# Thirteen instead of seven source columns gathered row by row, part of the rows from ScalarE's queue

**Trace summary.** One profiled execution on the slowest core, in us unless ns is written; L12 is line 12 of the kernel. 1 busy time (PEld: TensorE's weight loads), 2 busy tenths in 40 slices (PEclk: granted clock), 3 DMA queues, 4 the chain that ended last, 5 costly groups with the idle time before them and its releaser, 6 DMA issues. The chain is left out here.

```text
span 738.6 us, 17566 instructions
## 1 busy us (share of the span) xinstructions
PE 690.7 (94%) x4440; PEld 579.8 (79%) x4521; DVE 685.3 (93%) x1505; ACT 652.7 (88%) x1429; POOL 557.0 (75%) x590
## 2 busy tenths in 40 slices
PE   1999999999999999999999999999999999999940
PEld 1788888888888888888888888888888888888830
DVE  4799999999999999999999999999999999999960
ACT  1699999999999999999999999999999999999970
POOL 6777777777777777777777777777777777777776
PEclk9999999999999999999999999999999999999995
DMA  6755675766666655665675665575576566563422
GB/s 157 250 181 172 210 252 182 233 223 223 212 206 216 227 196 182 232 228 177 217 245 177 228 233 179 200 254 188 178 255 208 197 227 215 177 225 113 163 105 95
DMA packets 43030, 148.43 MB, mean 201 GB/s; under 512 B 15264, under 2 KB 17986, under 8 KB 30387
## 3 DMA queue, kind: packets, MB, share of 16 engines
q1 hardware_dynamic: 22289, 110.87, 41.1%
q0 software_dynamic: 18528, 36.42, 18.2%
q10 hardware_dynamic: 2112, 0.01, 0.2%
HBM read 84.71 MB, written 64.30 MB: 202 GB/s over the span
## 5 line engine op out<-in xcount | busy, mean ns | idle before, releaser
L588 ACT ACTIVATE node_z<-node_z,shift,scale 128x128 f32<-128x128 f32 x735 | 303.4, 489 | 0.0
L916 POOL DMA_INDIRECT out<-edge_z,out_t x196 | 191.6, 978 | 59.8 <-issue 58.6
L890 POOL DMA_INDIRECT dst_x<-in_x,dst_t x187 | 176.7, 945 | 57.0 <-issue 54.9
L890 POOL DMA_INDIRECT src_x<-in_x,src_t x180 | 171.4, 952 | 54.9 <-issue 51.5
L457 PEld LDWEIGHTS out_ps<-w_out,node_u 128*128 128x128 f32 x1568 | 206.7, 192 | 6.8 <-ACT node_u L570 0.7
L457 PE MATMUL out_ps<-w_out,node_u 128*128 128x128 f32 x1568 | 206.8, 275 | 4.1 <-ACT node_u L570 0.2
L694 DVE BATCH_NORM_STATS2 stats<-node_z 128x6 f32<-128x256 f32 x392 | 149.7, 424 | 1.8
L673 DVE TENSOR_TENSOR node_xT<-turned_ps,node_xT 128x512 fp32r<-128x512 f32 x196 | 134.4, 686 | 8.5 <-ACT node_xT L562 2.0
L570 ACT ACTIVATE node_u<-pre_ps,b_u 128x512 f32<-128x512 f32 x196 | 134.2, 685 | 3.1 <-PE pre_ps L425 2.9
L689 DVE TENSOR_TENSOR node_z<-out_ps,node_x 128x512 f32<-128x512 f32 x196 | 133.1, 679 | 1.7 <-PE out_ps L457 1.6
L562 ACT ACTIVATE node_xT<-turned_ps 128x512 fp32r<-128x512 f32 x196 | 115.1, 587 | 7.2 <-PE turned_ps L417 7.2
(11 more groups left out here) (95 smaller groups left out, 965.3 us busy)
## 6 DMA issues: line engine op xcount, KB each, us to landing
node_x<-in_x SPq DMA_DIRECT2D x49, 1024.0 KB
out<-node_z SPq DMA_DIRECT2D x48, 1024.0 KB, 4.1
src_x<-in_x SPq DMA_DIRECT2D x936, 0.5 KB
same<-goes_on SPq DMA_DIRECT2D x24, 256.0 KB
out<-edge_z,out_t POOLq DMA_INDIRECT x196
dst_x<-in_x,dst_t POOLq DMA_INDIRECT x187
src_x<-in_x,src_t POOLq DMA_INDIRECT x180
out<-node_z SPq DMA_DIRECT2D x1, 832.0 KB
```

Source lines behind the costliest of these rows:

```text
L588: scaled = act.activation(z, z, ACT.Identity, bias=shift[:, t % 2, b:b + 1], scale=scale[:, t % 2, b:b + 1])
L890: pool.indirect_dma_start(to[:, j, :], None, x[:, :], bass.IndirectOffsetOnAxis(ap=index[:, c + j:c + j + 1], axis=0)).then_inc(done, 16)
L916: pool.indirect_dma_start(out[:, :], bass.IndirectOffsetOnAxis(ap=index[:, j:j + 1], axis=0), rows[:, j, :], None, bounds_check=N - 1, oob ...
```

**Timings so far.**

- time, median of 3 runs: 741.0 us (740.84 to 741.17)
- the profiled execution: 740.23 us
- its span: 738.6 us
- PE busy: 690.7 us (94%)
- DVE busy: 685.3 us (93%)
- ACT busy: 652.7 us (88%)
- POOL busy: 557.0 us (75%)

**Reference program.**

```python
edge_input = concatenate([x[src], x[dst]], axis=-1)
h = relu(edge_input @ msg_w1 + msg_b1)
message = h @ msg_w2 + msg_b2
messages = segment_sum(message, dst, num_segments=100000)
u = relu(concatenate([x, messages], axis=-1) @ upd_w1 + upd_b1)
y = x + u @ upd_w2 + upd_b2
out = (y - mean(y)) / sqrt(var(y) + 1e-5)      # by row
```

**Modification.** The columns gathered by row become thirteen, of the groups 8, 11, ..., 44. Each is spread over three steps. In a step the sync engine issues 25, 25 or 24 rows, and ScalarE's queue issues 18: it loads their numbers into registers after its first copy of the step, then issues one row after each of the first blocks of every normalise run (4, 2, 5 and 4 rows in the runs 0 to 3) and one after each of three other activations. TensorE waits for both parts before it turns the column. The diff:

```diff
--- before.py
+++ after.py
@@ -28,8 +28,11 @@
 FIRST = 2
 
 
-BY_ROW_STEPS = (24, 20, 24, 20, 20, 20)
-BY_ROW_LAST = 42
+BY_ROW_STEPS = (25, 25, 24)
+BY_ACT_STEPS = (18, 18, 18)
+
+BY_ACT_RUNS = (4, 2, 5, 4)
+BY_ROW_FIRST, BY_ROW_LAST = 8, 44
 
 
 
@@ -56,9 +59,10 @@
     CHECKED = GROUPS - 2
     SPLIT = 10
     REST_ROWS = E - P * (COLS - 1)
-    assert 0 < REST_ROWS <= 2 * BY_ROW_STEPS[1] and sum(BY_ROW_STEPS) == P
-    BY_ROW = [g for g in range(len(BY_ROW_STEPS), BY_ROW_LAST + 1, len(BY_ROW_STEPS))]
-    assert BY_ROW[-1] <= BY_ROW_LAST and BY_ROW_LAST + 4 < GROUPS - 1
+    assert 0 < REST_ROWS <= 2 * BY_ROW_STEPS[1] and sum(BY_ROW_STEPS) + sum(BY_ACT_STEPS) == P
+    assert len(BY_ACT_STEPS) == len(BY_ROW_STEPS)
+    BY_ROW = [g for g in range(BY_ROW_FIRST, BY_ROW_LAST + 1, len(BY_ROW_STEPS))]
+    assert BY_ROW_FIRST >= AHEAD and BY_ROW_LAST + 4 < GROUPS
     assert E % SPLIT == 0 and N < FAR
 
     src_pad = nc.dram_tensor("src_pad", [E_PAD], I32).ap()
@@ -203,7 +207,7 @@
             sem(n) for n in ("checks_made", "last_dst_in", "far_made", "any_far_made"))
         src_gathered, dst_gathered = (sems(n, AHEAD) for n in ("src_gathered", "dst_gathered"))
         scattered = sems("scattered", EDGE_RING)
-        src_by_row, rest_by_row = sems("src_by_row", 2), sem("rest_by_row")
+        src_by_row, src_by_act, rest_by_row = sems("src_by_row", 2), sems("src_by_act", 2), sem("rest_by_row")
         turned, turn_copied = sem("turned"), sem("turn_copied")
         low_made, weights_high, weights_low = sem("low_made"), sem("weights_high"), sem("weights_low")
         pre_done, u_done = sem("pre_done"), sem("u_done")
@@ -400,7 +404,8 @@
                     pe.wait_ge(src_gathered[q], src_gathered_to(t - 1))
                     if t - 1 in BY_ROW:
                         k = BY_ROW.index(t - 1)
-                        pe.wait_ge(src_by_row[k % 2], 16 * P * (k // 2 + 1))
+                        pe.wait_ge(src_by_row[k % 2], 16 * sum(BY_ROW_STEPS) * (k // 2 + 1))
+                        pe.wait_ge(src_by_act[k % 2], 16 * sum(BY_ACT_STEPS) * (k // 2 + 1))
                     if t == GROUPS:
                         pe.wait_ge(rest_by_row, 16 * 2 * REST_ROWS)
                 elif what == "dst":
@@ -581,11 +586,38 @@
                 wait(act, scale_done, t)
                 act.activation(std[:, blocks], stats[:, t % 2, blocks, 2], ACT.Sqrt, bias=eps[:, :], scale=1.0 / P).then_inc(std_done, 1)
 
-            def normalise(t, blocks, last=False):
+            def numbers_of(t):
+
+                for k, g in enumerate(BY_ROW):
+                    part = t - (g - len(BY_ACT_STEPS))
+                    if 0 <= part < len(BY_ACT_STEPS):
+                        if part == 0:
+
+                            act.wait_ge(turned, turn_place[g - AHEAD + 1, "src"] + 1)
+                        c, n = QUAD * g + QUAD - 1, BY_ACT_STEPS[part]
+                        first = sum(BY_ROW_STEPS) + sum(BY_ACT_STEPS[:part])
+                        _, index = nc.values_load_multi_w_load_instructions(
+                            list_rows[c % P:c % P + 1, c // P, SRC, first:first + n], engines=[mybir.EngineType.Activation],
+                            min_val=0, max_val=N - 1, skip_runtime_bounds_check_because="it is the number of a row of x")
+                        return [(src_x[first + p:first + p + 1, g % AHEAD, QUAD - 1, :], i, src_by_act[k % 2])
+                                for p, i in enumerate(index)]
+                return []
+
+            def gather_by_row(rows, n):
+                for _ in range(min(n, len(rows))):
+                    to, i, done = rows.pop(0)
+                    act.dma_start(to, x[bass.ds(i, 1), :]).then_inc(done, 16)
+
+            def normalise(t, run, rows=None, last=False):
                 act.wait_ge(shift_done, t + 1)
-                for b in blocks:
+                left = BY_ACT_RUNS[run]
+                for b in ACT_RUNS[run]:
                     z = block_of(t, b)
                     scaled = act.activation(z, z, ACT.Identity, bias=shift[:, t % 2, b:b + 1], scale=scale[:, t % 2, b:b + 1])
+                    if rows and left:
+
+                        gather_by_row(rows, 1)
+                        left -= 1
                 if last:
                     scaled.then_inc(act_normed, 1)
 
@@ -615,6 +647,9 @@
                     copy_turned(t, 0)
                 if t == 0:
                     act.wait_ge(b_u_in, 16)
+                if t == 1:
+                    act.wait_ge(lists_in, 16 * 6)
+                rows = numbers_of(t)
                 if has_edges(t - 1):
                     edge_relu(t - 1)
                 if nodes:
@@ -622,9 +657,10 @@
                     node_relu(t, 0)
                     copy_turned(t, 2)
                 if has_nodes(t - 2):
-                    normalise(t - 2, ACT_RUNS[2])
+                    normalise(t - 2, 2, rows)
                 if nodes:
                     node_relu(t, 1)
+                    gather_by_row(rows, 1)
                 if t == 0:
                     fold()
                 if t:
@@ -634,20 +670,23 @@
                     copy_turned(t, "dst")
                 if nodes:
                     node_relu(t, 2)
+                    gather_by_row(rows, 1)
                 if has_nodes(t - 2):
-                    normalise(t - 2, ACT_RUNS[3], last=True)
+                    normalise(t - 2, 3, rows, last=True)
                 if edges:
                     ends_relu(t)
                 if nodes:
                     copy_turned(t, 3)
                 if has_nodes(t - 1):
-                    normalise(t - 1, ACT_RUNS[0])
+                    normalise(t - 1, 0, rows)
                 if edges:
                     message_bias(t)
+                    gather_by_row(rows, 1)
                 if nodes:
                     node_relu(t, 3)
                 if has_nodes(t - 1):
-                    normalise(t - 1, ACT_RUNS[1])
+                    normalise(t - 1, 1, rows)
+                assert not rows
 
             with nc.allow_non_contiguous_dma(reason="one edge in a partition"):
                 for g in range(FIRST):
@@ -659,8 +698,8 @@
             for t in range(STEPS):
                 step(t)
             edge_relu(GROUPS)
-            normalise(GROUPS - 1, ACT_RUNS[2])
-            normalise(GROUPS - 1, ACT_RUNS[3], last=True)
+            normalise(GROUPS - 1, 2)
+            normalise(GROUPS - 1, 3, last=True)
             deviation(GROUPS)
 
         @block.vector
```

**After the run.** Change in run time: +14.2%.

| | before | after |
|---|---|---|
| time, median of 5 runs | 741.1 us | 846.8 us |
| ratio, 95% interval | | 1.142 (1.141 to 1.144) |
| span of the profiled execution | 738.6 us | 844.6 us |

The account below looks back on a forecast made before the run. GpSimd's transfers were taken to set the end: 738.6 less 7.5 us gives 731.1, but a likely ScalarE slip of 5 us puts the compute end at 726.3 and the kernel near 735 in the profile, 736 us in time, range 731 to 760.

Parts of the forecast that it names:

- The price of the load on ScalarE: ScalarE's load of 18 row numbers in 39 steps: mostly falls into the wait for edge_pre, leaving 0.3 us a step.
- Rows on ScalarE's queue: Row issues behind ScalarE's normalise blocks nearly hide, some 0.05 us left of each, 0.9 us a step.
- The way to a slower time that the prediction named: Rows don't hide behind ScalarE's activations: 0.1 us left of each, 1.2 us overrun a step, about 770 us; slower overall 0.38.
- The gain of 7.5 us: Six indirect gathers of 1.25 us leave GpSimd, all on the path that sets the end: 7.5 us.
- four scatters after the end of the compute: At the kernel's end, four scatters of 1.28 us after 721.3 us and about 3.6 us more make 730 us.
- The chain of 1.27 us transfers without a gap: GpSimd issues indirect transfers every 1.25 to 1.28 us from first groups to last; its scatters end the kernel.
- 0.86 us that ScalarE had free in a step: ScalarE's two waits in a step, 0.59 and 0.27 us, set against 1.2 us of added load and rows.

**Why the prediction was wrong.**

**The main cause.** The change cuts a column of 128 row numbers at 25, 50, 74, 92 and 110. A load of row numbers into registers that doesn't start at a multiple of four took 4.1 to 6.1 us instead of 1.4 to 2.0 us, and on both queues that is two of the three loads of a column. With only the starts of the loads aligned, and the same rows issued by the same engines, the kernel took 761.0 us instead of 846.8: 86 of the 105.7 us. The kernel before, with only its cuts moved to 21, 41, 65, 85 and 105, went from 740.1 to 804.9 us.

**The price of the load on ScalarE** was the step that failed first. The prediction took the sync engine's 1.45 us, thought most of it would fall into ScalarE's wait of 0.59 us, and put 0.3 us a step beside it. Measured: a median of 4.2 us, a standstill of 4.0 us (104.2 / 26) ahead of edge_u in two steps of three, TensorE and VectorE behind it. With ScalarE's loads unaligned and the sync engine's aligned the kernel took 889.6 us (one execution).

**The sync engine had no term in the sum.** It went from 20 or 24 rows a step to 24 or 25, at 0.4 us or more each, in a step of 14.1 us in which it had waited for the compute for 2.0 us on average; the longer loads took more than the rest, and with no wait left between its two block transfers the first two row issues behind them took 0.7 to 1.0 us each in place of 0.3. With ScalarE neither loading nor issuing anything, just as before the change, the kernel still took 841.4 us, as VectorE waited for block stores that came late out of the full queue; with the sync engine's loads aligned as well, 752.9 us. So either queue alone was enough for most of the loss, and mending one alone brought nothing (842.1 and 889.6 us against 846.8).

**Rows on ScalarE's queue** were taken to hide behind the activations, with 0.05 us left of each. That was right, and even the rest is nil: with all 702 row issues and one load in place of 39, and 20 rows a step on the sync engine, steps took 14.0 to 14.1 us and the kernel 739.7 us. The way to a slower time that the prediction named, rows that don't hide, isn't what happened; its direction came true through the loads. Its price of about 770 us also took ScalarE's waits off twice: an overrun of 47 us with the waits already taken off, put on the end of the compute (721.3 us) and followed by the same 8.7 us of scatters, gives 777 us.

**A short load isn't free either.** Put back into that kernel, the 38 aligned loads cost 41.5 us (781.2 against 739.7), 1.1 us each, where the prediction left 0.3 us of each. They block the queue right ahead of edge_u, and they take 1.4 us, or up to 3.5 us when the sync engine's block store and block load move at the time.

**The gain of 7.5 us** from six GpSimd transfers wasn't to be had. The prediction counted four scatters after the end of the compute; eight wait for the store of the last block. With the compute at its old length (the kernel of 739.7 us) GpSimd stood 4.1 us before these eight, and the last scatter came 1.6 us earlier, not 7.5; the time was 0.9997 (0.9986 to 1.0008) of that before. The chain of 1.27 us transfers without a gap looked like the limit, but the compute and its last store ran only 1.6 us behind it.

**The clock** added a little: the granted clock was 0.97 on average between 100 and 600 us and 0.72 from 418 to 424 us, right after a stretch of 6 us in which TensorE was busy for 3.1 us, so it fell to the lower of its two levels (1.2 and 2.4 GHz) for part of that time. It follows the standstills and doesn't cause them, but it adds to them: ScalarE waited 7.0 us for TensorE's turned blocks between 100 and 700 us. In the run with only the sync engine's loads aligned it was 22.2 us, at a mean granted clock of 0.926 against 0.966.

The Trainium skill, in "Runtime: NRT & Kernel Launch" under "Instruction fetch mechanics", gives about 200 ns for each register that a TENSOR_LOAD fills, "even for bulk". Its loads read HBM, those of this kernel a tile in SBUF. The unaligned loads agree all the same: 4.2 us for 18, 4.4 us for 20 and 5.3 us for 25 numbers are 0.21 to 0.23 us each. The aligned ones don't: 20 numbers in 1.40 us are 0.07 us each, and there the measurement decides. By the page's figure 18 numbers are an estimated 3.6 us, against the 0.86 us that ScalarE had free in a step.

The Trainium skill's "DMA: Bandwidth & Descriptors" says under "Issuing engines are not separate DMA queues" that transfers issued from different engines end up on the same 16 DMA engines. This case fits: 18 rows a step issued from ScalarE's queue cost no time, while 25 with their loads on the sync engine's cost 12.6 us in all. And the register loads of one queue were longer when the other's block transfers moved.

**What to carry to other kernels.**

Before work is moved to another engine's queue, sum up the whole round of every queue that takes part, the loads of registers with it, against the step: an engine whose page shows it idle can have a full queue. Start each load of numbers into registers at a multiple of four, and move it away from the instruction that the other engines wait for. Where a chain without gaps sets the end, look how far behind it the next chain ends before its savings are counted: here it was 1.6 us.

**What the runs showed of the hardware that was not expected.**

- A load of row numbers from SBUF into registers takes 1.4 to 2.2 us for 18 to 28 numbers from a start at a multiple of 16 bytes, and 0.21 to 0.23 us a number (4.1 to 5.7 us, undisturbed) from any other of the starts tried (4 or 8 bytes off; 12 wasn't tried), on the sync engine's queue as on ScalarE's.
- On ScalarE's queue it also depends on the block transfers of 1 MB. With aligned loads and 25 rows on the sync engine, loads that began 3.9 us or more after the block store's issue took 1.43 to 1.63 us, and nearly all of those within 3.5 us 2.0 to 2.6 us; with the store issued 0.1 to 1.0 us ahead of the load and the block load 2.8 us after its start (20 rows on the sync engine) it was 3.2 to 3.5 us, and with an unaligned start and both blocks issued around it 5.8 to 6.4 us. With only ScalarE's loads aligned, three aligned loads that began 0.8 to 1.2 us after the store and 0.3 to 0.8 us after the block load took 3.8 to 4.1 us. That is how they go together in the traces; which path they share wasn't tried.
- So a faster sync engine went with a slower kernel twice (889.6 in one execution against 846.8 us, 781.2 against 761.0 us). Its blocks then moved while ScalarE loaded, and ScalarE's 39 loads together took 163.4 in place of 144.8 us and 97.9 in place of 68.7 us; in the first case the lower granted clock added its part.
- Issues of one-row transfers on the sync engine's queue start 0.41 us apart, but the first two behind a block store and a block load issued back to back mostly took 0.7 to 1.0 us each, in place of 0.29 and 0.25 us where the block store was issued 3 us or so before the block load.
- A row issue of 0.23 us on ScalarE's queue costs nothing between two activations: blocks started 0.39 us apart with or without it.
